# Convolution, attention and mixture of experts on one core: the first expert's halves in pieces, the variance on VectorE, the first tile loads gated by image, the pads one image sooner

### Which function is being tuned?

```python
x = x + conv_attn(x)                    # channel attention: q, k, v by 1x1 products, softmax over channels
t = tokens(x)                           # (8, 256, 192)
t = t + attention(layernorm(t))         # softmax(q k^T / 4) v, then the output product
h = layernorm(t).reshape(-1, 192)
probs = softmax(h @ Wr + br)            # 8 experts
topk_w, topk_i = top_k(probs, 2); topk_w /= topk_w.sum(-1)
for e in range(8):
    he = gelu(h @ Wfc[e] + bfc[e]) @ Wproj[e] + bproj[e]      # 192 -> 768 -> 192
    out += where(topk_i == e, topk_w, 0).sum(-1)[:, None] * he
x = t + out
```

### What was edited?

- The pieces of the first expert's halves are made in another order, and two of the three `w_lo` pieces stand earlier in VectorE's program.
- VectorE makes `var1` and `var2`; GpSimd keeps only the power. `scales` stands behind `h_sb`.
- The load of `bpr_s` stands behind the second expert's weights.
- The pads are written before the last routing step, from the counts after seven images, three times 128 rows per expert; the last image's scatters wait for them.
- Tile loads 0, 1 and 2 wait for the last image's scatters only if the first expert's count after seven images does not fill them (`tab_n`).
- The table of tiles makes `tab_b` first; scales and `packed` are made before the last step.
- 60 warm-up products come ahead of the wait for `tab_b`, 30 behind it.

```diff
-            sp.dma_start(bpr_s[...], b_pr.to_broadcast([P, E * C])).then_inc(S["w_b_in"], 16)
             load_expert(image(0, 1), W_A)
             load_expert(image(0, 1), W_B, W_A)
...
             next_x(image(0, 1))
+            sp.dma_start(bpr_s[...], b_pr.to_broadcast([P, E * C])).then_inc(S["w_b_in"], 16)
             next_expert(image(1, 0))
...
         def images(eng, step, prepare, ready=None, between=None):
...
             step(None, image(N // 2, -1), image(N // 2, -2))
+            if between is not None:
+                between()
             step(None, None, image(N // 2, -1))
...
         def pad(eng, experts):
             eng.wait_ge(S["cnt_i_ok"], 1)
             for e in experts:
-                row = eng.value_load(cnt_i[0:1, e:e + 1], min_val=e * CAP, max_val=e * CAP + TOK)
-                eng.dma_start(xrows[bass.ds(row, P), :], padb[:, :]).then_inc(S["pad_in"], 16)
+                row = eng.value_load(cnt_i[0:1, e:e + 1], min_val=e * CAP, max_val=e * CAP + TOK - HW)
+                eng.dma_start(xrows[bass.ds(row, PADS * P), :].rearrange("(t p) c -> p t c", p=P),
+                              padb[:, :].unsqueeze(1).to_broadcast([P, PADS, ROW])).then_inc(S["pad_in"], 16)
# SyncE, end of stage one and first tile loads
-            for off in (-1, 0, 1):
-                store(image(last, off))
+            store(image(last, -1))
+            store(image(last, 0))
             pad(sp, range(E // 2))
+            store(image(last, 1))
...
-            sp.wait_ge(S["tab_ok"], 1)
-            rows = [first_row(tile(0, u)) for u in range(2)]
             sp.wait_ge(S["pad_in"], 16 * E)
             sp.wait_ge(S["spare_in"], 16 * SPARE)
-            for sem in SCAT_A:
-                sp.wait_ge(sem, 16 * T * TOPK * (N // 2))
+            sp.wait_ge(SCAT_A[0], 16 * T * TOPK * (N // 2))
+            sp.wait_ge(S["need_ok"], 1)
+            need = [sp.value_load(tab_n[0:1, u:u + 1], ...) for u in range(FIRST)]      # FIRST = 3
+            sp.wait_ge(S["tab_ok"], 1)
             for u in range(RING):
-                load_tile(tile(0, u), rows[u] if u < len(rows) else first_row(tile(0, u)))
+                row = first_row(tile(0, u))
+                sp.wait_ge(SCAT_A[1], need[u] if u < FIRST else 16 * T * TOPK * (N // 2))
+                load_tile(tile(0, u), row)
# GpSimd
-                    g.tensor_scalar(var1[:, :], mv1[:, :, 1], EPS, None, ALU.add).then_inc(S["var1_ok"], 1)
-                    g.tensor_scalar(var2[:, :], mv2[:, :, 1], EPS, 2.0 ** (-2 * H_EXP), ALU.add, ALU.mult).then_inc(S["var2_ok"], 1)
+                    if l1 is None:
+                        pool.wait_ge(S["pad_in"], 16 * E)
# ScalarE: in the second step fc, rest, pr instead of pr ahead of u_sb; the pads from between
-                if second:
-                    larger_pr(l1)
                 if l1 is not None:
                     ... copy(u_sb)
                 if second:
                     larger_fc(l1)
                     larger_rest(l1)
+                    larger_pr(l1)
-            images(act, step, prepare)
-            pad(act, range(E // 2, E))
+            images(act, step, prepare, between=lambda: pad(act, range(E // 2, E)))
# VectorE: in norm
+                v.tensor_scalar(var[:, :], mv[:, :, 1], EPS, scale, ALU.add, ALU.mult).then_inc(var_ok, 1)
# VectorE: in step
+                if second:
+                    small_halves(l1, W_A, W_C, 0)              # ahead of p_nm
...
+                if second:
+                    small_halves(l1, W_C, W_D, 0)              # behind p_nm
...
                 if second:
                     small_halves(l1, W_D, W_END, 1)
-                    small_halves(l1, W_A, W_C, 0)
-                    small_halves(l1, W_C, W_D, 0).then_inc(S["wlo_ok"], 1)
...
-                if l1 is not None and l0 is not None:
-                    scales(l0)
                 if l0 is not None:
                     ... h_sb
+                if l1 is not None and l0 is not None:
+                    scales(l0)
# VectorE: between (ahead of the last routing step)
+                dve.wait_ge(S["cnt_ok"], N - 1)
+                v.tensor_copy(cnt_i[:, :], cnt[0:1, :]).then_inc(S["cnt_i_ok"], 1)
+                v.tensor_scalar(full[:, :], base_j[0:1, 1:FIRST + 1], cnt[0:1, 0:1], None, ALU.is_le).then_inc(S["full_ok"], 1)
+                v.tensor_scalar(tab_n[:, :], full[:, :], -16.0 * T * TOPK, 16.0 * T * TOPK * (N // 2), ALU.mult, ALU.add).then_inc(S["need_ok"], 1)
+                ... wx_all, inv_fc, inv_pr, g_sc, memset of packed (they stood behind tab_b)
# VectorE, tables: behind ge_j come gj, b_j, tab_b; then e_j, packed, same_j, tab_p, tab_w
# (before: e_j, gj, b_j, tab_e, same_j, tab_w, tab_b, then the scales, packed, tab_p)
# TensorE
+            warm_up(WARM_C)
             pe.wait_ge(S["tab_ok"], 1)
-            warm_up(WARM_C)
+            warm_up(WARM_D)                                     # 30
```

More of the change, by code:

```diff
@@ L46 @@
 FC_EXP = 5
-WARM_A, WARM_C = 32, 60
+WARM_A, WARM_C, WARM_D = 32, 60, 30
 WARM_L1 = (36, 14, 4, 14)
@@ L60 @@
 OUT_ROWS = TOK + P
+PADS = HW // P + 1
+FIRST = 3
 W_B, W_A, W_C, W_D, W_END = 0, F, 2 * F, 3 * F, 3 * F + FT * C
@@ L76 @@
 var1_ok var2_ok
-cnt_i_ok ne_ok cmp_ok til_ok cumt_ok cum_ok ge_ok jmp_ok ej_ok gj_ok bj_ok tab_ok xra_ok ffn_scales
+cnt_i_ok full_ok need_ok ne_ok cmp_ok til_ok cumt_ok cum_ok ge_ok jmp_ok ej_ok gj_ok bj_ok tab_ok xra_ok ffn_scales
 xg_in0 xg_in1 xg_in2 xg_in3 xg_in4 xg_in5 pk_ok tab_p_ok xt_mm xt_ev fcw_ok fc_mm gelu_ok ghi_ok gs_ok pr_mm os_ok o_ok scat_c0 scat_c1 same_ok after_ok
@@ L221, in conv_attn_moe_kernel @@
         cnt_i = sb("cnt_i", [1, E], I32)
+        full = sb("full", [1, FIRST])
+        tab_n = sb("tab_n", [1, FIRST], I32)
         n_e = sb("n_e", [P, E])
@@ L231, in conv_attn_moe_kernel @@
         b_j = sb("b_j", [P, TILES])
-        tab_e = sb("tab_e", [1, TILES], I32)
         tab_b = sb("tab_b", [1, TILES], I32)
@@ L270, in halves, with images @@
             return words.bitcast(F16)
-        def images(eng, step, prepare, ready=None):
+        def images(eng, step, prepare, ready=None, between=None):
             step(image(0, 0), None, None, prepare)
@@ L370, in _ @@
             load_expert(image(0, 0), W_B, W_A)
-            sp.dma_start(bpr_s[:, :, :].rearrange("p e c -> p (e c)"), b_pr.to_broadcast([P, E * C])).then_inc(S["w_b_in"], 16)
             load_expert(image(0, 1), W_A)
@@ L399, in _ @@
             next_x(image(0, 1))
+            sp.dma_start(bpr_s[:, :, :].rearrange("p e c -> p (e c)"), b_pr.to_broadcast([P, E * C])).then_inc(S["w_b_in"], 16)
             next_expert(image(1, 0))
@@ L421, in load_tile @@
                 sp.dma_start(xg[:, t.u, :], xrows[bass.ds(row, P), :]).then_inc(XG_IN[t.u], 16)
-            sp.wait_ge(S["tab_ok"], 1)
-            rows = [first_row(tile(0, u)) for u in range(2)]
             sp.wait_ge(S["pad_in"], 16 * E)
             sp.wait_ge(S["spare_in"], 16 * SPARE)
-            for sem in SCAT_A:
-                sp.wait_ge(sem, 16 * T * TOPK * (N // 2))
+            sp.wait_ge(SCAT_A[0], 16 * T * TOPK * (N // 2))
+            sp.wait_ge(S["need_ok"], 1)
+            need = [sp.value_load(tab_n[0:1, u:u + 1], min_val=16 * T * TOPK * (N // 2 - 1), max_val=16 * T * TOPK * (N // 2)) for u in range(FIRST)]
+            sp.wait_ge(S["tab_ok"], 1)
             for u in range(RING):
-                load_tile(tile(0, u), rows[u] if u < len(rows) else first_row(tile(0, u)))
+                row = first_row(tile(0, u))
+                sp.wait_ge(SCAT_A[1], need[u] if u < FIRST else 16 * T * TOPK * (N // 2))
+                sp.sem_inc(S["pace_sp"])
+                load_tile(tile(0, u), row)
             with sp.Fori(1, TILES // RING) as i:
@@ L482, in step @@
                 if l0 is not None:
-                    pool.wait_ge(S["mv1_ok"], l0.n + 1)
-                    alone()
-                    g.tensor_scalar(var1[:, :], mv1[:, :, 1], EPS, None, ALU.add).then_inc(S["var1_ok"], 1)
                     pool.wait_ge(S["var1_ok"], l0.n + 1)
@@ L489, in step @@
                 if l1 is not None:
-                    pool.wait_ge(S["mv2_ok"], l1.n + 1)
-                    alone()
-                    g.tensor_scalar(var2[:, :], mv2[:, :, 1], EPS, 2.0 ** (-2 * H_EXP), ALU.add, ALU.mult).then_inc(S["var2_ok"], 1)
                     pool.wait_ge(S["var2_ok"], l1.n + 1)
@@ L640, in step @@
                 if second:
+                    act.wait_ge(S["sc_ok"], l1.n + 1)
                     larger_fc(l1)
                     larger_rest(l1)
+                    larger_pr(l1)
                 if l0 is not None and steady:
@@ L713, in alone, with norm @@
                 dve.sem_inc(S["pace_dve"])
-            def norm(im, src, st, mv, st_ok, mv_ok):
+            def norm(im, src, st, mv, var, scale, st_ok, mv_ok, var_ok):
                 for t in range(T):
@@ L724, in norm @@
                 last.then_inc(mv_ok, 1)
+                dve.wait_ge(mv_ok, im.n + 1)
```

(39 more changed lines are left out.)

### What did one profiled run look like?

The page is one execution under the profiler, slowest core; times in us unless marked ns, Lnnn a source line. Parts: engine busy times, 40 slices in busy tenths (PEclk is TensorE's granted clock), DMA queues, the critical chain, the costliest instruction groups (busy, mean ns, idle before and its releaser), DMA issues.

```text
span 340.3 us, 9847 instructions
## 1 busy us (share of the span) xinstructions
PE 293.6 (86%) x3009; PEld 260.6 (77%) x3010; DVE 235.9 (69%) x730; ACT 216.2 (64%) x473; POOL 144.9 (43%) x151
## 2 busy tenths in 40 slices
PE   8977989999999999998316897999989999989940
PEld 6765868797878777886216897999989999989930
DVE  3243777978788878986664568487886878878830
ACT  2348477696868676964222776677768787867720
POOL 4010050454727272727452034454464646464451
PEclk9997999999999999999957999799999999999995
DMA  6990164446272717001124122424343343343331
GB/s 187 331 344 22 35 244 161 118 127 202 89 235 52 272 32 245 22 29 37 54 97 128 38 34 41 68 36 71 46 61 53 51 67 50 58 64 56 48 36 12
DMA packets 25131, 33.62 MB, mean 99 GB/s; under 512 B 3088, under 2 KB 22324, under 8 KB 24084
## 3 DMA queue, kind: packets, MB, share of 16 engines
q1 hardware_dynamic: 17380, 25.93, 24.7%
q0 software_dynamic: 7152, 7.02, 13.5%
q10 hardware_dynamic: 576, 0.40, 0.4%
HBM read 23.16 MB, written 10.17 MB: 98 GB/s over the span
## 4 chain that ended last, share of the span: by engine, by line
PE 33%; DMA 22%; DVE 19%; issue 9%; POOL 6%; ACT 4%; SPq 3%; POOLq 2%; DVEq 1%; ACTq 0%
DMA out<-o_sb,early 13%; PE ps L1250 8%; PE ps L1260 5%; PE ps L1037 4%; DMA raw<-w_ffn 4%; PE ps L1038 4%; DMA early<-xrows 4%; PE ps L1182 3%; POOL rstd L495 2%; DVE st L718 2%; POOL var L492 2%; POOL h_sb L502 1%; PE ps L1108 1%; PE ps L1203 1%; ACT raw L702 1%
## 5 line engine op out<-in xcount | busy, mean ns | idle before, releaser
L544 POOL DMA_INDIRECT out<-o_sb,early x39 | 69.7, 1786 | 83.2 <-DVE o_sb L1012 50.8
L1250 PE MATMUL ps<-xt_sb,raw 128*128 128x128 f16 x1170 | 73.0, 221 | 0.2 <-ACT xt_sb L554 0.2
L1018 DVE SCALAR_TENSOR_TENSOR raw<-raw,g_sc 128x512 f16<-128x512 f32 x78 | 44.9, 616 | 36.7 <-ACT raw L702 36.7
L1250 PEld LDWEIGHTS ps<-xt_sb,raw 128*128 128x128 f16 x1170 | 67.8, 99 | 0.5 <-ACT xt_sb L554 0.4
L1260 PE MATMUL ps<-w_hi,raw 128*128 x468 | 62.4, 247 | 1.9 <-DVE raw L1018 1.9
L697 ACT ACTIVATE raw<-ps,inv_fc 128x512 f32<-128x512 f32 x78 | 41.2, 577 | 29.7 <-PE ps L1250 29.7
L1260 PE MATMUL ps<-w_lo,raw 128*128 x234 | 57.8, 247 | 0.0
L702 ACT ACTIVATE raw<-raw,g_sc 128x512 f16<-128x512 f32 x78 | 43.5, 610 | 0.1
L1260 PEld LDWEIGHTS ps<-w_hi,raw 128*128 128x128 f16 x468 | 38.9, 98 | 4.3 <-issue 2.3
L522 POOL DMA_INDIRECT xrows<-pay,dst x32 | 33.2, 1038 | 15.1 <-issue 12.5
L578 ACT ACTIVATE w_hi<-raw,w_sc 128x768 f32 (+3 forms) x32 | 32.1, 1008 | 6.0 <-DVE w_sc L766 6.0
(11 more groups left out here) (196 smaller groups left out, 572.1 us busy)
## 6 DMA issues: line engine op xcount, KB each, us to landing
raw<-w_ffn SPq DMA_DIRECT2D x8, 1344.0 KB, 7.2
early<-xrows SPq DMA_DIRECT2D x39, 97.0 KB, 1.9
raw<-w_ffn SPq DMA_DIRECT2D x8, 384.0 KB, 5.1
xcm<-x_cm SPq DMA_DIRECT2D x8, 192.0 KB, 4.4
xtm<-x_tm SPq DMA_DIRECT2D x8, 192.0 KB, 4.5
out<-t SPq DMA_DIRECT2D x8, 192.0 KB, 2.0
xrows<-padb SPq DMA_DIRECT2D x11, 97.0 KB, 11.0
bpr_s<-b_pr SPq DMA_DIRECT2D x1, 768.0 KB, 10.2
```

The source lines that it names most:

```text
L544: g.indirect_dma_start(out, bass.IndirectOffsetOnAxis(xg[:, t.u, COL_DST:COL_DST + 1].bitcast(I32), 0), o_sb[:, t.u, :], None, compute_op= ...
L1018: v.scalar_tensor_tensor(g_lo[:, fc.g, a:b, :], g_sb[:, fc.g, a:b, :], g_sc[:, bass.ds(e_fc, 1)], g_hi[:, fc.g, a:b, :], ALU.mult, ALU.sub ...
L1250: last = mm(bank(B_FC[fc.g][h], P, b - a, P)[:, f - a, :], w[:, fc.g, at + f * P:at + (f + 1) * P], xt_sb[:, fc.g, x, :], start=i == 0, st ...
```

### How long did it take before?

| | |
|---|---|
| median of 3 runs (lowest to highest) | 339.29 us (338.67 to 339.84) |
| profiled execution: its own time, and its span | 342.13 us, 340.3 us |
| mean granted TensorE clock | 0.959 |
| busy: PE, DVE, ACT, POOL | 293.6, 235.9, 216.2, 144.9 us |
| chain that ended last, by line (its largest) | DMA out<-o_sb 13%, PE L1250 8%, PE L1260 5%, DMA raw<-w_ffn 4%, POOL rstd L495 2%, POOL var L492 2% |
| `bpr_s<-b_pr`, issue to landing | 768 KB, 10.2 us |
| `xrows<-padb`, 11 DMAs, issue to landing | 97 KB each, 11.0 us |

### What happened to the run time?

The kernel now needs 1.2% more time.

The changed kernel takes 344.0 us (median of 10 runs, 341.47 to 345.8) where the kernel before, run beside it, takes 340.16 us (338.67 to 344.13): 1.0115 times as long, 95% interval 1.0073 to 1.0158. It is slower by 3.8 us. The profiled execution took 346.84 us (span 345.0 us, mean clock 0.951) and is a slow one that the median leaves out.

| us from the start of the span | before | after | change so far |
|---|---|---|---|
| seven starts of the y products (`attT_sb,v_sb`), first | 34.74 | 34.44 | -0.3 |
| second, where the steady steps begin | 53.19 | 52.39 | -0.8 |
| seventh, five steps later | 142.31 | 144.44 | +2.1 |
| last counts and places (`dst`) | 175.05 | 177.65 | +2.6 |
| first tile load | 183.94 | 186.94 | +3.0 |

What follows compares the result with a forecast made beforehand. The change acts on stage one and the passage, with tiles as before, so gains ahead of them reach the end: 3 (start) + 2.5 (steady) + 4.2 (passage) + 0.5 (last routed image's hops), or 10 us, giving 329.0 us, between 324.5 and 334.5.

Steps and rivals of the forecast that it cites:

- the steady steps: Stage one's repeating steps: 0.8 us from four steps by variance leaving GpSimd, h_sb order neutral; together about 2.5 us won.
- the passage: Stage one to two: loads no longer bind, weight copies start 0.5 us sooner, first product near 183, about 4.2 us sooner.
- The start: First steps: about 2.2 us from moving the bpr_s load, about 0.9 us from two w_lo pieces in idle time; together 3 us.
- the attention path close behind: Steady steps: attention stands close behind GpSimd's variance and power chain, so only 0.8 us was taken from four such steps.
- Scales behind h_sb: Steady steps: VectorE gains about 0.6 us a step, but w_sc about 1.5 us later against ScalarE's 0.7 us spare eats that.
- the condition: Passage: if the first expert fills three tiles after seven images, tile loads no longer bind and the weight copies do.
- The rival: Strongest way to the other side: late w_sc, tripled pads, small first expert, start's gain lost; about 342 us, slower at 0.04.
- the pads: Rival's term at the passage: the tripled pads hold up the last scatters by 3 us; slower at 0.04.
- the small expert: Rival's term at the passage: the first expert is too small to open its tiles; no separate size, slower at 0.04.
- the start's gain lost: Rival's term: the first steps' gain, forecast as 3 us, is lost too; slower at 0.04.
- the late `w_sc`: Rival's term: later w_sc holds ScalarE and thus attention in all six steady steps by some 0.8 us; slower at 0.04.

### Why was the prediction wrong?

The forecast was 329 us, 10 us less than before. The kernel took 344.0 us, 3.8 us more than the 340.16 us measured beside it. The main cause of the loss is the steady steps: making the variance on VectorE and moving `scales` behind `h_sb` lengthened five of them from 89.1 to 92.05 us, and with these two moves undone and all else kept, the ratio to before fell from 1.0115 to 0.9997. A changed passage, 0.9% slower by itself, took most of what a better start, 1.3% faster by itself, had brought. Two terms of the sum failed: the steady steps, forecast as 2.5 us won, came out at about 3 to 4 us lost, and the passage, forecast as 4.2 us won, at about 2.9 us lost. Against the forecast the passage is the larger miss, about 7 us.

- **The start, forecast at 3 us: right in kind, a little small.** With the load of `bpr_s` moved and the second step's halves reordered alone, the kernel was 1.3% faster (0.9809 to 0.9927), some 4.5 us. The wait of ScalarE for the second expert's weights, 2.58 us before, was down to 0.61 us in that kernel, and the step with the halves in pieces took 16.82 us for 18.45 us; that is 2.0 and 1.6 us where I had 2.2 and 0.9. In the profiled execution of the whole change only 0.8 us of it shows at the second image's y products (`attT_sb,v_sb`, one group for each image). There it lies 5.0 us behind the kernel with the new start alone. Of these, 3.9 us arise ahead of the first image's y products, where the weights came 0.7 us later than in that kernel, TensorE idled 1.21 us and then ran at half clock for 6 us, and 1.1 us arise in the step behind them, which has the steady moves in it. With the pads put back and the rest of the change kept, TensorE idled 0.34 us there and kept its clock, and 4.8 us of the start show (48.39 for 53.19 us at the second y products).
- **The steady steps, forecast as 2.5 us won: the step that failed first.** I gave GpSimd's lost variance 0.8 us in every other step and did not put what VectorE takes over into its serial order; that term stood at nothing. Steps, from one image's y products to the next, alternate between short ones of 17.5 us and long ones of 18.3 us in the kernel before. The variance is 0.17 us of work, but it has to wait for `mv`, the mean and variance that VectorE itself has just made, and the next instruction stands behind it: 0.32 us at the first place and 0.38 us at the second. With the variance on VectorE as the only steady change, the short steps went from 17.52 to 18.22 us, exactly this. GpSimd gave nothing back there: its `h_sb` slid under VectorE's `w_lo` and grew from 1.19 to 2.51 us, so that it ended 4.3 us behind the start of `mv` as before. In the long steps, the ones that I had in mind, it ended 0.9 us sooner (4.31 for 5.22 us), and VectorE's wait of 1.09 us for it went away, but 0.70 us of that went to the two variances, and VectorE then waited 0.59 us for TensorE's products; the step took 18.39 us for 18.28 us. So the 0.8 us and the attention path close behind were right, and the cost on VectorE was missing in every step. The sum was also loose: four such steps at 0.8 us are 3.2 us and not 2.5, and the trace of before has only three steps with the power stretched to 1.76 us or more.
- **Scales behind h_sb, forecast as neutral: wrong in the sum, half right in the mechanism.** I had it that ScalarE's late `w_sc` eats the gain. ScalarE did wait longer for it, 12.0 us in seven waits for 6.0 us before. With the variance on GpSimd the late `scales` cost 3.9 us in five steps, as GpSimd's power is stretched to 1.76 us in every one of them and VectorE waits about 1 us for GpSimd; with the variance on VectorE they cost 0.66 us. The two moves together cost 2.9 us in these five steps, and 3.8 us with the step ahead of them.
- **The passage, forecast as 4.2 us won: the condition did not hold.** It hung on the first expert filling three tiles after seven images. Routing the inputs by the reference gives that expert 10 rows in all and 6 in the first seven images, where the gate asks for 128, 256 and 384. In the trace the first load goes out at 186.94 us, 0.2 us behind the last scatter's landing at 186.71 us. So the gate never opens with these inputs. The weight copies did start 1.0 us sooner behind the counts (6.04 for 7.09 us), but nothing waited for them, and only the costs of the passage remain. The last scatters wait for tripled pads: issued at 180.00 us, the places known at 177.84 us, a delay of 2.2 us where it was 1.0 us, and 2.1 to 3.8 us in all the profiles with these pads. And TensorE, whose 90 warm-up products ended at 184.2 us as the 60 had before, now idles 4.82 us for 1.80 us and starts stage two at half clock: 3.41 + 2.44 us for the first 60 products in place of 1.85 + 1.84 us. I had priced the first as a rival and not seen the second. Not all of the second belongs to the change: with the old passage and the new start the first 30 products took 3.10 us too, in the one profile there is. The changed passage alone measured 1.0086 (1.0036 to 1.0137).
- **The rival was named too weakly, and is near by luck in part.** The sentence on the other side had the pads and the small expert right and came out at 342 us, near the 344.0 us measured, but it stood at a chance of 0.04. The small expert alone should have had far more: nothing in the rows said that the first expert was large. Its other two terms did not come true: it had the start's gain lost, which was there when measured alone, and it put the loss in the steady steps on the late `w_sc` and not on VectorE's order.

What the early gate would be worth with an expert that opens it was not tried, nor the changed steady steps with the old passage.

### What carries over to other kernels?

Before work moves from a waiting engine to a busy one, write out the busy engine's order and ask whether a full turn of the loop runs through it. If it does, the price is the distance from the instruction ahead to the instruction behind, wait included, and not the busy time of the one that moves. A gate that depends on data is worth what the data make of it: look up the counts before giving it a term in the sum. And look at where a row of warm-up products ends against the first real product: here 90 products started sooner, ended where the 60 had ended, and left 4.82 us of idle time ahead of a later start. Warm-up products that reach it were not tried.

### What did the runs show of the hardware?

- A VectorE instruction that waits for its own engine's result starts late, if briefly. From the start of `mv` to the start of the instruction behind it is 0.16 us without a wait and 0.40 us with one, both 128x2 instructions; between the two stand the wait and, in this kernel, one semaphore increment. The Trainium skill, "VectorE: DVE Perf Modes", section "The DRAIN you can't avoid", measures no extra cost for a semaphore behind each of eight copies; for these short dependent instructions the traces here show 0.24 us, and they decide.
- GpSimd slows down beside VectorE's `w_lo`, which reads two tensors from SBUF: the variance took 0.19 to 0.22 us alone and 1.41 us beside it (`w_lo` itself 1.42 us), the power 0.69 and 1.76 us, half of `h_sb` 1.14 and 2.51 us. With the variance gone from GpSimd, the next instructions moved into its place and `h_sb` was the one hit. The Trainium skill, "GPSIMD Engine Reference", section "1. Specifications", has the two engines share their SBUF interfaces, with contention when a VectorE instruction has two SBUF inputs; the traces agree.
- Whether TensorE lost its clock at one place of the program went with how long it had just idled there, and this shifts between kernels and executions. At 28 to 29 us it fell to 0.50 in three profiles, behind 1.16, 1.21 and 2.51 us of idle time, and stayed at 1.00 in five, behind 0.54 us or less. At the start of stage two it stayed at 1.00 behind 1.80 us in one profile and fell to 0.50 behind 1.95 us in another. The time of the steady steps, as in the table of the five steps, is then a better measure than the time of one run.
- Identical code can also differ at a full granted clock: the first pairs of products behind the opening warm-up took 0.81 to 0.88 us in five profiles and 1.38 to 1.62 us in three, with 1.00 granted in the record of both kinds. The cause is open; it is worth 2.6 us.
- On SyncE a read of a register value from SBUF costs about 0.55 us (three of them from 182.91 to 184.58 us in the kernel with the pads put back), and six tile loads with a read between them took 6.13 us to issue where 5.27 us had done with two rows read ahead.
